# The last round's way from the end of attention to the expert table, in another order

## The edit

The parts of the last round behind attention's scores are put in another order, some routing work is split by halves, and some is moved to GpSimd.

- TensorE: the last five second scores (`scores(None, k)`) come without output projections or transposes between them; `project_o(0)` follows `add_o(6)` and is split around `add_o(7)`. The norm's transposes and router matmuls of both halves come next, and only then shared-expert matmuls: one unit before the positions, one before the table, the other two and both `shared_down` behind the table.
- VectorE: the norms of the two halves are interleaved; experts, slots and places are worked out by halves; the chosen counts of earlier tiles are no longer added on VectorE but by further ones-matmuls of TensorE.
- GpSimd: groups, group bases and rows of the table by halves (`group_rows`).
- ScalarE: keeps the logits; the exponential of the last round's weights, with VectorE's weights and their spreading, comes behind the expert pairs.

```diff
@@ TensorE @@
+            def last_positions(j):
+
+                key = ("pos", j)
+                pe.wait_ge(chosen_ready.sem, chosen_ready.at(LAST, j + 1))
+                pe.wait_ge(*plan.before(key, LAST))
+                for i in range(2):
+                    t = 2 * j + i
+                    rows = plan.of(key, LAST)[:, i * E1:(i + 1) * E1]
+                    pe.matmul(rows, earlier[:, :], chosen[:, t, :], start=True, stop=False)
+                    for a in range(t):
+                        pe.matmul(rows, ones_bf[:, :], chosen[:, a, :], start=False, stop=False)
+                    mm = pe.matmul(rows, ones_bf[:, :], before[:, 0, :], start=False, stop=True)
+                mm.then_inc(plan.fills(key, LAST), 1)
...
+                add_o(3, (1,))
+                turn_maxima(3)
+                scores(None, 11)
+                add_o(4)
+                scores(None, 12)
+                scores(None, 13)
+                add_o(5)
+                scores(None, 14)
+                scores(None, 15)
+                add_o(6)
+                project_o(0, (0,))
+                add_o(7)
+                project_o(0, (1,))
+                multiply_zeros(("zeros_att", 0), 3, r)
+                project_o(1)
+            multiply_zeros(("zeros_att", 1), 24, LAST)
+            transposes(pe, "moe", 4, xf, 0, LAST)
+            multiply_zeros(("zeros_att", 2), 3, LAST)
             route(0, LAST)
-            for g in range(2):
-                shared_hidden(g, 0, LAST)
-            multiply_zeros(("zeros_att", 2), 7, LAST)
+            multiply_zeros(("zeros_att", 3), 3, LAST)
             transposes(pe, "moe", 4, xf, 1, LAST)
+            multiply_zeros(("zeros_att", 4), 3, LAST)
             route(1, LAST)
+            shared_hidden(0, 0, LAST)
+            last_positions(0)
+            last_positions(1)
+            shared_hidden(1, 0, LAST)
+            add_to_table(LAST)
             for g in range(2):
                 shared_hidden(g, 1, LAST)
-            positions(LAST)
-            shared_down(0, LAST)
-            multiply_zeros(("zeros_att", 3), 12, LAST)
-            add_to_table(LAST)
-            shared_down(1, LAST)
+            for j in range(2):
+                shared_down(j, LAST)
@@ VectorE @@
+            def last_experts(j):
+
                 key = ("R", j)
-                dve.wait_ge(*plan.full(key, d))
-                logits = plan.of(key, d)[:, 0:2 * E1].rearrange("p (t e) -> p t e", t=2)
-                dve.tensor_copy(lgt[:, H[j], :], logits)
-                dve.tensor_tensor(biased[:, H[j], :], logits, rt_bias[:, :].unsqueeze(1).broadcast_to([P, 2, E1]),
-                                  ALU.add).then_inc(plan.drains(key, d), 1)
-                dve.wait_ge(*plan.drained(key, d))
+                dve.wait_ge(*plan.full(key, LAST))
+                logits = plan.of(key, LAST)[:, 0:2 * E1].rearrange("p (t e) -> p t e", t=2)
+                link(dve.tensor_tensor(biased[:, H[j], :], logits, rt_bias[:, :].unsqueeze(1).broadcast_to([P, 2, E1]),
+                                       ALU.add))
+                for t in (2 * j, 2 * j + 1):
+                    ins = dve.max(mx[:, t, :], biased[:, t, :])
+                link(ins)
+                settle(dve)
+                for t in (2 * j, 2 * j + 1):
+                    ins = dve.max_index(ix[:, t, :], mx[:, t, :], biased[:, t, :])
+                link(ins)
+                dve.tensor_scalar(group_u[:, H[j], :], ix[:, H[j], 0:TOPK], 2, None, ALU.logical_shift_right)\
+                    .then_inc(shifted, 1)
+                dve.tensor_copy(ixf[:, H[j], :], ix[:, H[j], 0:TOPK]).then_inc(ids_ready, 1)
+                dve.wait_ge(ids_ready, j + 1)
+                link(dve.tensor_tensor(oh[:, H[j], :, :],
+                                       ixf[:, H[j], :].unsqueeze(3).broadcast_to([P, 2, TOPK, E1]),
+                                       iota[:, 0:E1].unsqueeze(1).unsqueeze(1).broadcast_to([P, 2, TOPK, E1]),
+                                       ALU.is_equal))
+                link(dve.tensor_tensor(prod[:, H[j], 0:2, :], oh[:, H[j], 0:2, :], oh[:, H[j], 2:4, :], ALU.add))
+                with nc.allow_low_precision(reason="sums of zeros and ones up to one are exact"):
+                    dve.tensor_tensor(chosen[:, H[j], :], prod[:, H[j], 0, :], prod[:, H[j], 1, :], ALU.add)\
+                        .then_inc(chosen_ready.sem, 1)
+
+            def last_slots(j):
+
+                key = ("pos", j)
+                dve.wait_ge(*plan.full(key, LAST))
+                dve.tensor_tensor(
+                    prod[:, H[j], :, :], oh[:, H[j], :, :], plan.of(key, LAST)[:, 0:2 * E1]
+                    .rearrange("p (t e) -> p t e", t=2).unsqueeze(2).broadcast_to([P, 2, TOPK, E1]), ALU.mult)\
+                    .then_inc(plan.drains(key, LAST), 1)
+                dve.wait_ge(*plan.drained(key, LAST))
+                link(dve.tensor_reduce(slot[:, H[j], :], prod[:, H[j], :, :], AX.X, ALU.add))
+                dve.wait_ge(base_ready, 3 * j + 3)
+                dve.tensor_tensor(lk[:, H[j], :], slot[:, H[j], :], place[:, H[j], :], ALU.add)
+                link(dve.scalar_tensor_tensor(over[:, H[j], :], slot[:, H[j], :], float(CAP), slot[:, H[j], :],
+                                              ALU.is_ge, ALU.mult))
+                dve.scalar_tensor_tensor(place[:, H[j], :], over[:, H[j], :], float(SLOTS), lk[:, H[j], :],
+                                         ALU.mult, ALU.add).then_inc(slots_ready, 1)
+                dve.wait_ge(slots_ready, j + 1)
...
+            output_rows(3)
+            keep_maxima(3)
+            output_columns(1)
+            for f in range(4, 8):
+                outputs(f)
+            asked = norms[0]
+
+            def powers(n):
+                dve.wait_ge(rstd_ready.sem, rstd_ready.at(LAST, asked + n))
+
             for j in range(2):
-                routed_logits(j, LAST)
-                routed_experts(H[j], LAST)
-            routed_counts(LAST)
-            routed_groups(LAST)
-            routed_slots(LAST)
-            routed_places(LAST, slice(0, TILES * TOPK // 2))
-            routed_places(LAST, slice(TILES * TOPK // 2, TILES * TOPK))
+                attended(j)
+                attended_moments(j)
+
+            def last_residual(j):
+                powers(j + 1)
+                link(add_scaled(j, tiles(h1, H[j]), x1))
+                add_shift(j)
+                moments(tiles(x1, H[j]), H[j])
+                ask(mv[:, H[j], 1], H[j])
+
+            last_residual(0)
+            last_residual(1)
+            dve.wait_ge(zero_filled, ZERO_FILL)
+            dve.wait_ge(xn_out, LAST * 16 * TOPK + CREDIT)
+            for j in range(2):
+                powers(j + 3)
+                normed(tiles(x1, H[j]), xf, H[j]).then_inc(u_ready.sem, 1)
+            for j in range(2):
+                last_experts(j)
+            for j in range(2):
+                last_slots(j)
+                routed_places(LAST, slice(j * HALF_CHOICES, (j + 1) * HALF_CHOICES))
             add_rows(LAST)
...
             result_rows()
             for g in range(2):
-                shared_gate(g, 1, g, LAST)
+                shared_gate(g, 0, g, LAST)
+            for j in range(2):
+                take_shift(j, 3).then_inc(x3_ready.sem, 1)
+            for j in range(2):
+                dve.wait_ge(*plan.drained(("R", j), LAST))
             routed_chosen_logits(LAST)
             routed_top(LAST)
-            routed_weights(LAST)
+            for g in range(2):
+                shared_gate(g, 1, g, LAST)
...
-                if p < ROUNDS:
-                    dve.tensor_tensor(spread[:, p * TILES:(p + 1) * TILES, :, :],
-                                      wts[:, p, :].rearrange("p (t k) -> p t k", k=TOPK).unsqueeze(3)
-                                      .broadcast_to([P, TILES, TOPK, LANES]),
-                                      lane_mask.unsqueeze(1).unsqueeze(1)
-                                      .broadcast_to([P, TILES, TOPK, LANES]), ALU.mult).then_inc(spread_ready, 1)
+                if p < LAST:
+                    spread_weights(p)
+            routed_weights(LAST)
+            spread_weights(LAST)
@@ ScalarE @@
+            expert_exp(LAST)
...
-            expert_exp(LAST)
-            tail_scalar(act)
+            tail_scalar(act, expert_exp)
@@ GpSimd @@
+            def group_rows(j):
+                choices = slice(j * HALF_CHOICES, (j + 1) * HALF_CHOICES)
+                pool.wait_ge(ids_ready, j + 1)
+                pool.wait_ge(shifted, j + 1)
+                pool.tensor_copy(group_f[:, H[j], :], group_u[:, H[j], :]).then_inc(group_ready, 1)
+                pool.wait_ge(group_ready, 2 * j + 1)
+                pool.tensor_tensor(in_group[:, choices, :], group_f[:, H[j], :].rearrange("p t k -> p (t k)").unsqueeze(2)
+                                   .broadcast_to([P, HALF_CHOICES, EGROUPS]),
```

(121 more changed lines are left out.)

11 lines of the change are left out of this document (4 added, 7 removed).

## The computation

```python
x = hidden_states                      # (8, 256, 256) float32, 2048 tokens
x = x + layernorm(mamba2_block(layernorm(x)))        # 32 heads, state 64, then a gated MLP
x = x + layernorm(lora_moe(layernorm(x)))            # 8 low-rank experts, top 2
x = x + layernorm(attention(layernorm(x)))           # 16 heads of 16, causal
x = x + layernorm(moe(layernorm(x)))                 # below

def moe(flat):                         # 64 experts, top 4, capacity 32, hidden 64
    logits = flat @ router_w.T
    _, idx = top_k(logits + router_bias, 4)
    w = take(softmax(logits), idx); w = w / w.sum(-1)
    # position of each choice among all earlier choices of the same expert; past 32 it is dropped
    tok_table, w_table = tables(idx, w)            # (64, 32)
    xg = flat[tok_table]
    y = (silu(xg @ gate_w) * (xg @ up_w)) @ down_w # per expert
    out = scatter_add(tok_table, y * w_table)
    return out + shared_experts(flat)              # 2 shared experts, hidden 256 each
```

## The kernel as it stood

| | us |
|---|---|
| median of 3 runs (lowest, highest) | 1093.74 (1091.02, 1098.24) |
| profiled execution: its time, its span | 1091.22, 1089.5 |
| TensorE matmul busy | 1000.3 (92%) |
| VectorE busy | 784.7 (72%) |
| ScalarE busy | 548.7 (50%) |
| GpSimd busy | 391.8 (36%) |
| mean granted TensorE clock | 0.989 |

### One profiled run, no edit

How to read it: one execution, slowest core, us unless ns; L and a number is a source line. 1 busy time by engine, 2 the same in 40 slices (tenths; PEclk the granted TensorE clock), 3 DMA queues, 4 the chain that set the end, 5 groups by cost and what they waited for, 6 DMA issues and landing times.

```text
span 1089.5 us, 22197 instructions
## 1 busy us (share of the span) xinstructions
PE 1000.3 (92%) x8288; PEld 608.9 (56%) x8288; DVE 784.7 (72%) x1763; ACT 548.7 (50%) x1178; POOL 391.8 (36%) x605
## 2 busy tenths in 40 slices
PE   6999899988999999988999999988999999989676
PEld 3445546654555666654545666654555666657442
DVE  5888635778889765778889755778889645677436
ACT  4888621345888321445888321446888321431212
POOL 3466301132676111132676011132676001141652
PEclk9999999999999999999999999999999999999888
DMA  6889400003445000003444000003445804105567
GB/s 222 295 293 312 155 1 20 1 2 100 146 129 150 5 1 20 20 2 101 146 135 146 2 1 20 20 2 100 147 143 152 201 1 108 29 2 155 163 231 301
DMA packets 74746, 113.84 MB, mean 104 GB/s; under 512 B 6167, under 2 KB 64542, under 8 KB 73744
## 3 DMA queue, kind: packets, MB, share of 16 engines
q1 hardware_dynamic: 71952, 104.63, 31.0%
q0 software_dynamic: 1536, 3.60, 1.1%
q10 hardware_dynamic: 1152, 4.19, 1.0%
HBM read 93.60 MB, written 19.40 MB: 104 GB/s over the span
## 4 chain that ended last, share of the span: by engine, by line
PE 62%; DVE 16%; ACT 8%; issue 7%; POOL 3%; DMA 3%; SPq 1%; DVEq 0%; POOLq 0%; ACTq 0%
PE bank L991 23%; PE bank L1088 5%; PE bank L1183 4%; PE bank L1300 3%; PE bank L1200 2%; DVE hf L1926 2%; PE bank L1103 2%; PE bank L1004 2%; DMA x<-cum_dram 2%; PE bank L1348 2%; PE bank L1402 2%; PE bank L1405 2%; DVE nmax L2376 1%; POOL rs L1752 1%; DVE stats L2090 1%
## 5 line engine op out<-in xcount | busy, mean ns | idle before, releaser
L991 PE MATMUL bank<-uT,w_in 128*128 128x512 f32 (+1 forms) x584 | 273.4, 607 | 3.5 <-DVE hf L1940 2.9
L1926 DVE SCALAR_TENSOR_TENSOR hf<-bank,conv_w,hf 128x510 f32<-128x510 f32 (+2 forms) x224 | 162.8, 743 | 35.7 <-ACT nmax L1599 20.2
L991 PEld LDWEIGHTS bank<-uT,w_in 128*128 128x128 f32 (+1 forms) x584 | 102.4, 188 | 122.4 <-issue 91.6
L1752 POOL TENSOR_TENSOR rs<-ve,half 128x2 f32<-128x2 f32 x56 | 38.9, 695 | 273.8 <-DVE ve L2079 273.7
L1582 ACT ACTIVATE hf<-bank,conv_b,conv_w 128x512 f32<-128x512 f32 x128 | 99.1, 775 | 51.1 <-PE bank L991 50.6
L991 PE MATMUL bank<-uT,w_gu 128*128 128x512 f32 x224 | 98.5, 593 | 0.0
L1183 PE MATMUL bank<-hf 64*64 64x128 f32 (+3 forms) x2048 | 88.1, 303 | 9.6 <-POOL hf L1815 4.3
L1183 PEld LDWEIGHTS bank<-hf 64*64 64x64 f32 x2048 | 74.0, 133 | 39.3 <-issue 31.4
L1560 ACT ACTIVATE xc<-bank 128x512 f32<-128x512 f32 x44 | 26.3, 597 | 104.1 <-PE bank L991 77.0
L2376 DVE TENSOR_REDUCE nmax<-bank 128x2 f32<-128x256 f32 (+1 forms) x128 | 65.0, 552 | 17.8 <-PE bank L1405 15.8
L991 PEld LDWEIGHTS bank<-uT,w_gu 128*128 128x128 f32 x224 | 42.3, 190 | 47.9 <-issue 47.4
(11 more groups left out here) (356 smaller groups left out, 2154.1 us busy)
## 6 DMA issues: line engine op xcount, KB each, us to landing
hf<-cum_dram SPq DMA_DIRECT2D x32, 384.0 KB, 3.6
dec<-cum_dram SPq DMA_DIRECT2D x32, 384.0 KB, 4.0
tmp<-cum_dram SPq DMA_DIRECT2D x32, 384.0 KB, 3.6
x<-cum_dram SPq DMA_DIRECT2D x32, 384.0 KB, 3.9
y_dram<-xf SPq DMA_DIRECT2D x16, 512.0 KB, 6.5
w_in<-in_w_in SPq DMA_DIRECT2D x1, 3584.0 KB, 11.4
w_in<-in_w_egu SPq DMA_DIRECT2D x6, 512.0 KB, 9.4
w_in<-y_dram ACTq DMA_DIRECT2D x5, 512.0 KB, 9.5
```

The source lines that it names most:

```text
L991: mm = pe.matmul(plan[key][0:n, :], w[:, k, cols], uT[:, k, :], start=k == 0, stop=k == DC - 1)
L1752: pool.tensor_tensor(rs[:, cols], ve[:, cols], half[:, cols], ALU.pow).then_inc(rstd_ready.sem, 1)
L1926: ins = dve.scalar_tensor_tensor(d, x, conv_w[:, j, TAPS - 1 - s:TAPS - s], d, ALU.mult, ALU.add)
```

## Expected

The last round was taken as latency-bound: one dependent chain from attention's end to the row table, whose addition releases everything behind it. Sum: 1093.74 - 4.3 + 1 = 1090.4 us, range 1086 to 1094.5.

## Timing with the edit

New time over old: 0.9958, so close to no change.

The changed kernel takes 1089.6 us, the median of 21 runs (1086.8 to 1093.84), against 1093.8 us for the kernel before, also of 21 (1091.02 to 1098.24). The ratio is 0.9958, 95% interval 0.995 to 0.9967: by it the kernel is 4.6 us faster, 3.6 to 5.5 us by the interval (each times 1093.8); the two medians lie 4.2 us apart. The profiled execution of the changed kernel took 1087.52 us and has a span of 1085.7 us.

What follows compares the result with a forecast made beforehand.

Steps and rivals of the forecast that it cites:

- Second projection near 980 us instead of 983.29: End of attention, last round: with all scores ahead of the output projection, the second projection starts near 980, not 983.29 us.
- Half 0's norm waits for half 1's: Norms of the last round: a counter-effect on the chain ahead of the table, named without a size.
- Little of the 6.96 us of shared matmuls is won: Ahead of half 1's router: 6.96 us of shared-expert matmuls move later, but VectorE's norms ended only shortly before them.
- Two to three microseconds from routing by halves: Ahead of the table: routing and slots by halves and groups on GpSimd take two to three microseconds off VectorE.
- The table 4.3 us earlier: The addition completing the row table, at 1010.96 us before, comes near 1006.6, 4.3 us earlier.
- One microsecond lost behind the table: Behind the table: eighth pair ready after about 40 us, GpSimd's scatter 40.2 us; nearly a tie, 1 us charged.
- The 14.4 us of shared matmuls: TensorE between table and first expert pair: 6.96 + 2 x 3.71 = 14.4 us of shared matmuls, where 3.71 stood before.
- Exponential and weights behind the pairs: Last round's exponential and weights move behind the expert pairs; included in the 1 us charged behind the table.

## Looking back

### Why the prediction was right

The forecast was 1090.4 us, within 1%, and 1089.6 us was measured. Its sum was 4.3 us won ahead of the table and 1 us lost behind it; the direction and the size held, its terms less well: two of them were too small and one had no price.

**The main cause.** The kernel is faster because the way from attention's last row maxima (VectorE's last reduction of them, called the mark below) to the finished expert table is shorter, 37.10 us for 44.32 in the profiled executions, of which 2.5 us are given back behind the table. The second half's norm starts 3.5 us earlier behind the mark, by the new order at attention's end, and from there to the table it takes 3.8 us less, by the shared matmuls out of the way and by the routing by halves. With attention's end, the norms and the routing put back in the old order, and the shared matmuls left in their new place, the kernel took 1.0001 of the time before (0.9989 to 1.0013), where the whole change takes 0.9958. That run lacked the old order's matmuls by zeros at attention's end and lost 2.3 us ahead of the second norm (27.30 us behind the mark for 24.99), with its second projection at a lower clock (3.01 us for 1.97), so it doesn't show that the moved shared matmuls are worth nothing: in its profile they won 3.1 us ahead of the table, and 2.6 us were given back behind it. That they are needed is shown: with them alone put back the kernel took 1.0027 (1.0016 to 1.0038), 7.5 us more than the changed one (the difference of the two ratios times 1093.8).

**Second projection near 980 us instead of 983.29.** Right, and undersized. It started at 979.07 us, in an execution whose mark was 1.04 us later; counted from the mark it came 5.3 us earlier (11.39 for 16.65 us), not 3.3.

**Half 0's norm waits for half 1's.** Right, but no cost was stated for it. The first half's norm moved from 14.41 to 20.55 us behind the mark, the second's from 24.99 to 21.54. From the second projection to the second norm it now takes 10.15 us for 8.34, since VectorE has both halves to do there. Behind it, with the same routing, the table follows the second norm after 15.56 us where it took 14.40 with the halves one after the other. That is 3.0 us in all. The forecast's other terms, 3.3 us and two to three, sum to more than its 4.3, so it allowed one to two us for this. TensorE's order has to change with VectorE's: with TensorE's order alone put back, the kernel took 1.0018 of the time before, about 6.6 us more than the changed one.

**Little of the 6.96 us of shared matmuls is won.** Undersized. In the kernel with the old norms and the old routing and the shared matmuls moved, the table follows the second norm after 16.26 us for 19.33, 3.1 us less. The transposes start 1.52 us after the start of that norm where they started after 3.09, and the matmuls of the positions 0.1 us after VectorE's last addition of counts where they started after 1.3. What the prediction didn't see either is that the earlier norms bring this work wholly onto the chain: left in its old place it kept the second half's transposes waiting until 1003.72 us though its norm began at 991.86.

**Two to three microseconds from routing by halves.** A little too much: in two kernels that differ by the routing alone and had the clock up on the router matmuls, the table follows the second norm after 16.26 and 14.40 us, 1.9 us less. In two others, with the clock fallen there, it is 20.34 for 18.54, of which some 0.4 us are the clock's, so 1.4. What left VectorE's serial work are its reduction of counts (1.93 us) and additions of earlier counts (0.87 us), against shorter operations by halves.

**The table 4.3 us earlier.** The four terms as measured, 5.3 - 3.0 + 3.1 + 1.9, give the 7.2 us of the profiled execution but for rounding. It is not always 7.2. With the same order of work up to the table, two other profiled executions had the table 40.07 and 40.08 us behind the mark, which is 4.2 us earlier than before. There the clock fell on the transposes and router matmuls: eight router matmuls took 1.81 us instead of 1.10. That this meets the forecast's 4.3 is luck: the forecast had the projection and the shared matmuls too small and no fall of the clock.

**One microsecond lost behind the table.** Too small for the profiled execution, and for a reason that was only half told. The last scatter starts 43.98 us after the table for 41.47. The 14.4 us of shared matmuls took 15.6 us, since the clock had fallen where TensorE waited for the second half's places; and the pairs, at 2.99 us each, then paced the scatters, two for each pair, which GpSimd alone issues every 1.29 us. In three executions where the clock had fallen earlier the last scatter came 42.6 us after the table, which is the 1 us that was charged. With three quarters of the down projection left out it came at 41.95 us and the kernel took 0.9938 of the time before.

**Exponential and weights behind the pairs.** They were charged as part of that microsecond and cost nothing that was measured: with them put back ahead of the pairs the kernel took 0.9966 (0.995 to 0.9982). Their matmuls took 6.99 us at the lower clock where they took 3.73 us before; put back they took 4.24 us, and TensorE then waited for the results being read back instead. The end follows the last scatter by 36.9 to 37.7 us in all ten profiles.

**What stays open.** The two parts don't add up in the medians: with attention's end and norms put back alone the kernel took 0.995 of the time before, with the routing put back alone 0.9957, so each alone kept the whole gain within 2 to 3 us by the intervals, and 3 to 3.5 us were expected for each. The likely reason, from one profile per kernel, is the clock. The order of the changed kernel leaves TensorE idle for 2.78 us ahead of the first transposes, and in five of the six profiles with this gap the clock falls behind it on the transposes and the router matmuls, all but that of the changed kernel itself, giving back 3 us where nothing else of the way to the table differs; the kernel before has no such gap. Counted against an execution with that fall (120.33 us from the mark to the end; it had the weights ahead of the pairs), attention's end put back costs 1.6 us, the routing 1.8, and both 4.5, which agrees with the ratios (4.7 us for both). Against it the profile of the kernel before is only 2.5 us longer (122.86 us), where the ratio says 4.6. But that execution took 1091.22 us, close to the fastest of 21 (1091.02), and its kernel's median is 1093.8, so its stages need not be those of the median. How many executions lose the 3 us isn't known either: filling the gap kept the clock up through the router in the profiled execution and gave 1089.19 us, which can't be told from 1089.6.

### What to carry to other kernels

When a tail is one dependent chain, find the point that releases everything behind it and count both sides from it: what comes off the chain ahead still has to run, and behind the point it is free only until it meets the next pace, here GpSimd's scatters. A reordering of one engine is rarely a change by itself: TensorE's new order and VectorE's had to go together, and the new place of the shared matmuls won 3.1 us ahead of the table and lost 2.6 behind it with the old norms, but was worth 7.5 us with the new ones. When an order is put back for a test, its fillers belong to it: in a test without them the clock fell, and 2.3 us were lost that are no part of the change. Where runs differ by more than the effect looked for, measure stages from a mark ahead of the change, and don't take one profile's stage for the median's.

### What the runs showed of the hardware

- The clock falls at a different place in executions of the same order of work. TensorE had 2.2 us of work from 985 to 990 us in both of two kernels with the same order; the changed kernel's profiled execution kept 1.00 there and fell to 0.66 at 1005 to 1010 us, the other was granted 0.83 and then 0.50, that is 1.2 of 2.4 GHz, on the router matmuls. The price was 3 us on the chain in one place (table 40.08 for 37.10 us behind the mark) and 1.4 us in the other (last scatter 43.98 for 42.59 us behind the table). The Trainium skill, in "TensorE: Matmul & The Clock Gate", section "What's actually happening", says that the number of slow matmuls at a kernel's start varies from run to run, 6, 11 or 14 for one kernel. These traces show such a variation in the middle of a kernel.
- Most scatters issued by GpSimd took 0.98 us and the next followed at 1.29 us, most gathers 0.95 and 1.25 us, in all ten profiles. In the kernel before, where no scatter waited longer than 0.31 us, the last of the 16 starts 41.47 us after the table, and little else matters there while TensorE keeps up.
- TensorE's clock at attention's end differed with the work that it had there. With matmuls by zeros and the first half's transposes there it was busy for 4.77 us from 980 to 985 us and granted 1.00; in a kernel without them it was busy for 2.87 us and granted 0.50, and its second output projection took 3.01 us for 1.97.
- In the changed kernel the clock fell again after TensorE had waited 2.18 us for VectorE at the last pair, to 0.62 from 1045 to 1050 us and 0.50 from 1050 to 1055. The 32 tiny matmuls of the weights took 6.99 us there for 3.73, without a change in the time that was measured.
